# A decoder on eight cores: another order of TensorE's work in the first self attention

### Which function is being tuned?

```python
q = jnp.einsum('bnd,hde->bhne', query, Wq) * scale
k = jnp.einsum('bmd,hde->bhme', query, Wk)
v = jnp.einsum('bmd,hde->bhme', query, Wv)
logits = jnp.einsum('bhne,bhme->bhnm', q, k)
attn = jax.nn.softmax(logits, axis=-1)
out = jnp.einsum('bhnm,bhme->bnhe', attn, v)
out = jnp.swapaxes(out, -1, -2).reshape(B, N, E * H)
return jnp.dot(out, Wp) + bp

x = x + _L0_attn_ref(_layernorm(x, axis=-1), L0_attn_Wq, L0_attn_Wk, L0_attn_Wv, L0_attn_Wp, L0_attn_bp)
```

### Which lines change?

On TensorE one turn of the loop becomes weighted sums of p-2, scores of p, turns of p-1, project_out of p-2 and project of p+2; project(3) moves ahead of the loop, and weigh(6) ahead of the last turns. On ScalarE, copy_out(p-2) moves ahead of the exponentials of pair p, and copy_probs(p-1) between those of its two heads. VectorE's and GpSimd's programs stay.

```diff
--- before.py
+++ after.py
@@ -608,19 +608,18 @@
             scores(1)
             context_keys_turn()
             turn_probs(0)
+            project(3)
             for p in range(2, PAIRS):
-                if p < PAIRS - 1:
-                    project(p + 1)
+                weigh(p - 2)
                 scores(p)
                 turn_probs(p - 1)
-                weigh(p - 2)
-                if p >= 3:
-                    project_out(p - 3)
+                project_out(p - 2)
+                if p < PAIRS - 2:
+                    project(p + 2)
+            weigh(PAIRS - 2)
             turn_probs(PAIRS - 1)
-            weigh(PAIRS - 2)
-            project_out(PAIRS - 3)
+            project_out(PAIRS - 2)
             weigh(PAIRS - 1)
-            project_out(PAIRS - 2)
             project_out(PAIRS - 1)
 
 
@@ -999,7 +998,11 @@
             for p in range(PAIRS):
                 if p < PAIRS - 1 and p != 1:
                     high(p + 1)
+                if p >= 2:
+                    copy_out(p - 2)
                 exps(2 * p)
+                if p >= 1:
+                    copy_probs(p - 1)
                 if p == 0:
                     copy_values(2)
                 if p == 1:
@@ -1012,12 +1015,8 @@
                     act.wait_ge(S["x_vo"], 1)
                     for hd in range(HX):
                         A(VO[:, 6 * hd * D:(6 * hd + MT) * D], pb((7, 5)[hd]), ACT.Copy).then_inc(S["x_voc"], 1)
-                if p >= 1:
-                    copy_probs(p - 1)
-                if p >= 2:
-                    copy_out(p - 2)
+            copy_out(PAIRS - 2)
             copy_probs(PAIRS - 1)
-            copy_out(PAIRS - 2)
             copy_out(PAIRS - 1)
```

### What did one profiled run look like?

How to read it: one execution, slowest core, us unless ns; L and a number is a source line. 1 busy time by engine, 2 the same in 40 slices (tenths; PEclk the granted TensorE clock), 3 DMA queues, 4 the chain that set the end, 5 groups by cost and what they waited for, 6 DMA issues and landing times.

```text
span 198.0 us, 3342 instructions; the slowest of 8 cores (192.5 to 198.2 us)
## 1 busy us (share of the span) xinstructions
PE 178.4 (90%) x1197; PEld 128.6 (65%) x1197; DVE 118.5 (60%) x314; ACT 94.9 (48%) x233; POOL 87.0 (44%) x151
## 2 busy tenths in 40 slices
PE   7299999999898889939999998899999998999993
PEld 2156676677664458818999946455665554599992
DVE  1514876665513665683589798589978311475555
ACT  2233877777724345424222454442865773274330
POOL 2303475566913799083995030369960000123230
PEclk9859999999999999995798889999999999999888
DMA  5999997000000000000000060000000000000000
GB/s 102 233 415 320 294 332 260 36 12 0 0 3 0 0 0 3 0 0 0 0 3 0 2 227 0 0 3 0 0 3 0 0 3 0 0 2 3 0 0 27
DMA packets 2563, 11.31 MB, mean 57 GB/s; under 512 B 274, under 2 KB 787, under 8 KB 1780
## 3 DMA queue, kind: packets, MB, share of 16 engines
q1 hardware_dynamic: 2548, 11.11, 17.4%
HBM read 10.98 MB, written 0.13 MB: 56 GB/s over the span
## 4 chain that ended last, share of the span: by engine, by line
PE 61%; DVE 15%; ACT 11%; issue 4%; DMA 4%; POOL 3%; SPq 0%; DVEq 0%
PE PP L235 57%; DMA a_wqk<-in_wqk 4%; ACT a_probs L970 4%; DVE e_max L1584 3%; DVE a_negmax L1244 2%; DVE x_normed L1209 2%; POOL a_probs L391 2%; PE PP L664 1%; ACT a_qk_high L963 1%; ACT e_probsT L1167 1%; ACT a_probsT L978 1%; PE PP L468 1%; DVE e_k_stacked L1386 1%; POOL rstd L354 1%; DVE bn_parts L1196 1%
## 5 line engine op out<-in xcount | busy, mean ns | idle before, releaser
L354 POOL TENSOR_TENSOR rstd<-var_eps,minus_half 128x2 f32<-128x2 f32 (+1 forms) x7 | 5.3, 755 | 54.9 <-DVE var_eps L1193 49.4
L235 PE MATMUL PP<-ones_for_clock 128*128 128x512 bf16 x85 | 22.7, 405 | 1.3 <-POOL ones_for_clock L376 1.3
L1167 ACT ACTIVATE e_probsT<-PP 128x512 f32<-128x512 f32 x32 | 17.8, 601 | 7.6 <-PE PP L235 7.3
L1584 DVE TENSOR_REDUCE e_max<-PP 128x2 f32<-128x1024 f32 x16 | 19.0, 1220 | 1.6 <-PE PP L235 1.5
L391 POOL TENSOR_SCALAR a_probs<-a_probs,a_recip 128x256 f32<-128x256 f32 x32 | 14.9, 483 | 11.4 <-DVE a_recip L1256 11.3
L970 ACT ACTIVATE a_probs<-PP,a_negmax 128x256 f32<-128x256 f32 x32 | 14.8, 472 | 7.9 <-DVE a_negmax L1244 7.9
L1414 DVE SCALAR_TENSOR_TENSOR pack_start<-PP,router,pack_start 128x128 f32<-128x128 f32 x50 | 14.3, 344 | 6.9 <-PE PP L235 6.9
L1092 ACT ACTIVATE silu<-PP 128x512 f32<-128x512 f32 (+1 forms) x17 | 9.9, 582 | 15.1 <-PE PP L235 15.1
L235 PEld LDWEIGHTS PP<-ones_for_clock 128*128 128x128 bf16 x85 | 8.1, 103 | 12.4 <-issue 5.4
L235 PEld LDWEIGHTS PP<-e_q_with_max,e_k_stacked 128*128 128x128 f32 x64 | 9.2, 188 | 6.5 <-issue 3.7
L453 POOL TENSOR_TENSOR hidden<-silu,up 128x256 f32<-128x256 f32 x9 | 6.6, 736 | 15.5 <-ACT silu L1092 15.5
(11 more groups left out here) (256 smaller groups left out, 463.7 us busy)
## 6 DMA issues: line engine op xcount, KB each, us to landing
c_w<-in_w SPq DMA_DIRECT2D x2, 1024.0 KB, 13.7
pack_fw<-in_fw SPq DMA_DIRECT2D x1, 1104.0 KB, 29.0
f_gate<-in_fg SPq DMA_DIRECT2D x1, 1088.0 KB, 24.4
f_up<-in_fu SPq DMA_DIRECT2D x1, 1088.0 KB, 5.2
pack_cw<-in_cw SPq DMA_DIRECT2D x1, 1028.0 KB, 18.7
pack_ew<-in_ew SPq DMA_DIRECT2D x1, 838.0 KB, 21.0
a_wqk<-in_wqk SPq DMA_DIRECT2D x1, 768.0 KB, 10.8
pack_aw<-in_aw SPq DMA_DIRECT2D x1, 768.0 KB, 12.2
```

What stands on the lines that cost most here:

```text
L235: return mm_(o, l, r, start=first, stop=last)
L354: nc.gpsimd.tensor_tensor(dst, src, halves[:, 0:src.shape[1]], ALU.pow).then_inc(done, 1)
L1167: A(PTE[k][:, 2 * j * N:(2 * j + 2) * N], pb(turned_bank(u)), ACT.Exp, scale=1.0 / math.sqrt(EY)).then_inc(S["e_exp"], 1)
L1584: V.tensor_reduce(ME[g % 2][:, :].rearrange("p (t j) -> p t j", j=JY)[:, :, j:j + 1], PP[k % 2][:, :].rearrange("p (t m) -> p t m", m=M), ...
```

### How fast was the old version?

| what | us |
|---|---|
| median of 3 runs | 197.48 (197.3 to 198.71) |
| profiled execution | 198.2 on its slowest core, core 1 (cores from 192.5 to 198.2) |
| PE busy | 178.4, 90% of the span |
| DVE busy | 118.5, 60% |
| ACT busy | 94.9, 48% |
| POOL busy | 87.0, 44% |
| chain that ended last | PE 61%, DVE 15%, ACT 11%, issue 4%, DMA 4%, POOL 3% |

### What did the forecast say?

The prediction took TensorE to bound the stage; later last turns, less the shorter end, put the stage 0.3 us later: 197.48 + 0.3 = 197.8 us. It predicted 197.7 us, between 196.5 and 198.9.

### What happened to the run time?

Run time went up by 1.3%.

| kernel | time, median of 4 runs (us) | range |
|---|---|---|
| before | 197.8 | 197.3 to 198.71 |
| after | 200.42 | 199.11 to 201.09 |

The ratio is 1.0127, 95% interval 1.0085 to 1.017: 2.6 us slower. The prediction had 197.7, between 196.5 and 198.9.

A forecast was written before the change was run, and what follows sets the result against it.

The forecast's parts named there:

- The loop can gain only 0.1 us a pair: In the loop: TensorE's work of about 4.45 us limits gains to 0.1 us on five pairs, 0.4 in all.
- a ring through the other engines: Beside TensorE in the loop: ScalarE's and VectorE's dependent copies, maxima and exponentials, claimed to take 4.54 us a pair.
- The scores come later, because more stands ahead of them: On TensorE: scores stand behind one more weigh and project_out, 1.08 and about 0.63 us; last scores 1.2 to 1.5 later.
- the sum: Over the stage: delays and gains together end it near 59.3, 0.3 us later, with everything behind it unchanged.
- weigh(5) was priced as if it never waits: On TensorE: each weigh was counted at 1.08 us, with no term for waiting on copied probabilities.
- The last exponentials wait behind a copy: At the stage's end on ScalarE: copy_probs(6) ahead of them keeps the last turns 1.3 to 1.5 us later.
- The end gives 0.9 us back: From the second half of the last turns to the stage's end: 3.6 us instead of 4.5, so 0.9 less.

### Why was the prediction wrong?

**The main cause.** The change puts the weighted sums of pair p-2 (`weigh`) ahead of the scores of pair p in TensorE's program. The sums wait for data that other engines deliver late; the scores behind them would not have to wait, and the maxima and exponentials of every later step hang on the scores. Three such waits, of 1.28, 0.90 and 0.90 us, appeared on TensorE; the first two stand straight ahead of scores, the third ahead of the last turns, where it costs little by itself, since the second half of those turns waits another 0.42 us for GpSimd's scaling. The attention stage grew from 34.0 to 36.3 us on all cores and the kernel from 197.8 to 200.42 us. With nothing but the scores put ahead of the weighted sums in the changed kernel, the stage took 33.9 us, and the time was 1.003 of that before, with an interval that includes no difference. On core 4 of the changed kernel the scores of the last pair, scores(7), started at 48.82, straight behind the weigh(5) that had waited until 47.80, though VectorE's low parts that they read had been ready by 45.46 and the bank that they write was free at about 47.2, after the exponentials of the pair before. The Trainium skill, "PSUM — Partial Sum Buffer", section "Engine vs sequencer instructions", says that matmuls start and complete in program order. This trace agrees, by the start at 48.82.

**The loop can gain only 0.1 us a pair: right in size by luck.** The prediction took 4.45 us as what TensorE needs for a pair, the least that a pair could cost, and drew the 0.1 us from a ring through the other engines that repeated after 4.54. But the scores were 4.45 us apart before the change already, and in the changed kernel they are 4.35 apart where nothing waits. So the gain came from TensorE's own part, which the prediction had as fixed. The operations of a pair are the same and only their neighbours changed: project_out starts 0.93 us after the turns before it, where weigh had started 1.02 us after them. Which neighbours give the 0.1 us was not separated.

**The scores come later, because more stands ahead of them: right in kind, too small in size.** The prediction put the last scores 1.2 to 1.5 us later. Counted from the first turn of the context's keys on core 0, whose granted clock in the stage was 1.00 in both executions (core 4 had 0.82 from 20 to 25 us before the change):

| start on core 0 (us) | before | after | later by |
|---|---|---|---|
| scores(2) | 2.33 | 4.69 | 2.36 |
| scores(6) | 20.91 | 22.84 | 1.93 |
| scores(7) | 24.49 | 27.19 | 2.70 |
| second half of the last turns | 29.46 | 32.63 | 3.17 |
| VectorE's addition | 34.02 | 36.33 | 2.31 |

Up to scores(6) the sum was 0.4 to 0.7 us short. The copy of the turned probabilities that now runs ahead of the context keys' on ScalarE was priced at 0.5 us, but it also waits for the turns that feed it. ScalarE's program after, on core 4, shows the idle time. `b_kT_high` began 2.06 us into the stage here; before the change it began 1.11 us into it, on core 0:

```profile
22.29 0.47 ACT L969 ACTIVATE a_probs<-PP,a_negmax 128x256 f32<-128x256 f32 x1
...
23.20 0.60 ACT L977 ACTIVATE a_probsT<-PP 128x512 f32<-128x512 f32 x1 [0.35 <-PE PP L519]
23.70 0.68 ACT L1010 ACTIVATE b_kT_high<-PP,pack_xw 128x512 fp32r<-128x512 f32 x1
```

**The step that failed: weigh(5) was priced as if it never waits.** From scores(6) to scores(7) another 0.8 us was lost, and this was in no term of the sum, which counted a weigh by its own 1.08 us. In the middle of the loop, project(p+2), about 1.1 us of TensorE's time, lies between the turns of a pair and the weigh that needs their copies. There it was just enough: the copy for weigh(4) ended at 43.34, and TensorE came to that weigh at 43.44. From pair 6 on there is no project left, so that cushion is gone. ScalarE's and VectorE's programs after, on core 4, ahead of the weigh at 47.80:

```profile
45.47 1.29 DVE L1243 TENSOR_REDUCE a_negmax<-PP 128x2 f32<-128x512 f32 x2
46.19 0.47 ACT L969 ACTIVATE a_probs<-PP,a_negmax 128x256 f32<-128x256 f32 x1 [1.18 <-DVE a_negmax L1243]
...
46.67 0.68 DVE L1250 COPY a_probsT<-PP 128x512 f32<-128x512 f32 x1
...
47.11 0.59 ACT L977 ACTIVATE a_probsT<-PP 128x512 f32<-128x512 f32 x1
```

Both copies stand behind the maxima of scores(6), VectorE's directly and ScalarE's behind the exponentials that need them. So scores(7) waited through weigh(5) on copies which themselves had waited on scores(6): a ring through the previous scores, closed by the new order. The list of waits names VectorE's copy, which ended at 47.35; ScalarE's ended at 47.70, just ahead of the weigh, and was the later. With the scores put first for the last two pairs alone the stage fell by 1.0 us, to 35.3; for pair 2 alone, which takes them out from behind the wait of 1.28 us, by 0.9 us, to 35.4, on the cores at clock 1.00.

**The last exponentials wait behind a copy: right in kind, too small in size.** The prediction named this wait but had the last turns only 1.3 to 1.5 us later, hardly more than the last scores. They were another 0.5 us later (3.17 against 2.70), the time of that copy: the last head's exponentials began 2.66 us after scores(7) before and 3.13 after, both on core 4. With the scores first for all pairs this remained: there scores(7) began 24.1 us into the stage, 0.4 earlier than before, and the second half of the last turns 30.1, 0.7 later.

**The end gives 0.9 us back: right.** From the second half of the last turns to VectorE's addition it took 4.56 us before and 3.70 after. The prediction had 4.5 and 3.6. This gain had 3.2 us of delay against it where the prediction had 1.3 to 1.5.

**The sum itself.** A delay of 1.3 to 1.5 us less a gain of 0.9 makes 0.4 to 0.6, not the 0.3 us that was added to the time. Of the 2.0 us between that 0.3 and the measured 2.3, about 0.2 lie here, about 0.6 ahead of scores(6), 0.8 at weigh(5) and 0.4 at the last copy.

**ScalarE's new order costs something, but it does not make the kernel slower.** It moved the context keys' copy back by 0.95 us, which is part of the first wait of 1.28 us, and it puts 0.5 us into the way of the last turns. With the scores first and this order kept, the stage was no longer than before, as the shorter end outweighs both. With ScalarE's old order under TensorE's new one the kernel took 222.68 us, 11% above before, since project_out then waited 2.48 us a pair for the copy of the weighted sums. The change needs ScalarE's part; its fault is one position on TensorE.

**The range.** It ended at 198.9 and missed because the sum took TensorE's own work per pair as the cost of every turn of the loop, the last two included, and left room only for errors in the terms that it had.

### What carries over to other kernels?

When a step is moved forward in an engine's program, ask what it waits for at its new place, and what behind it then waits although its own data is there; put first the step that feeds the longest chain. A steady turn of a hand-pipelined loop says nothing of its first and last turns: where a kind of work runs out, the cushion that hid a wait runs out with it, so place every wait again there. Judge such a change by the length of its own stage on all cores: here the stage grew by 2.3 us, and in the same profiled execution all that follows it shrank by 2.1 us.

### What was not expected of the hardware?

The length of the stage is steady to 0.1 us over eight cores, 33.99 to 34.09 us before and 36.28 to 36.35 after, though the stage begins anywhere between 21.11 and 25.04 us before. Before the change it even absorbed a lower clock: on core 4, with 0.82 from 20 to 25 us, scores(2) began 0.45 us later in the stage than on core 0 at 1.00, and the addition 0.06 us later. In another order it does count: with the scores put first for pair 2 alone the stage took 35.4 us on the cores at 1.00 and 37.2 on core 6, at 0.81 from 21.5 to 30 us and 0.89 from 30 to 40. The same matmuls in another order took another time at a granted clock of 1.00: one pair cost 4.45 us in the old order, 4.35 in the new and 4.26 with the scores first, in stretches without any named wait. Which pairs of neighbours cost the extra 0.1 us each was not separated.
